# A vision tower on one core: norms of three layers moved into neighbouring stages, six attention loads per step in long rows, the last projection split by channels

## The chip, the core and the metric

The kernel runs on one core of one Trainium2 chip. A core has five engines with an instruction stream each: PE (TensorE, matrix products into PSUM), DVE (VectorE), ACT (ScalarE), POOL (GpSimd) and SP (SyncE, which here only issues DMAs and waits). They meet through semaphores. DMAs are carried by 16 DMA engines. The metric is the device time of one execution in microseconds; lower is better.

## What is computed

The input is an activation of 4 batches of 512 tokens with 256 channels (`B = 4`, `T = 512`, `C = 256`). Four layers follow, every branch on a layer norm of the running residual `h`:

```
h = token mixing of x
h = h + attention0(norm(h))      # sparse: 64 keys per query, 16 heads of 16
h = h + ffn0(norm(h))            # 4-bit weights, activations rounded to a grid
                                 # whose step is max|activation| over the whole tensor
h = h + attention1(norm(h)) ; h = h + mixture of experts(norm(h))
h = h + spin attention(norm(h)) ; h = h + ffn2(norm(h))
h = h + attention3(norm(h)) ; ...
```

Three places matter for the change. `ffn0` rounds its input by `round(x / scale)` with `scale = max|x| / 32767`, so the norm and its largest absolute value over all 2048 rows must be known before its first product. `attention3` begins with a norm of its own, with weights (`g_attn`, `b_attn`), on top of the layer's plain norm, so its input is a norm of a norm; then come causal attention, eight steps of an inertial recurrence and a GELU feed-forward. After that, the last branch leaves only its closing norm: it adds `norm(norm(h)) * ln_g + ln_b` to `h`, and that is the result.

## The kernel before

All of `h` lies in SBUF as 16 tiles of 128 tokens by 256 channels (four tiles are one batch). The program is a row of stages. Each stage is a `stage(...)` (L70) with its own semaphores, buffers and a block of instruction streams; at its end all engines meet, so nothing of the next stage starts before the last instruction of the one before. In the trace the names of tiles carry the stage: `f0n` norm of the first feed-forward layer, `f0u` its gate and up products, `i_n` the norm ahead of the third attention (named a3 in the code), `i_s` the recurrence, `i_f` the GELU layer, `l_n` the last norm.

The norm stages: `quantised_ffn` (L1355) opens `f0n`, in which VectorE does, batch after batch, the statistics of four tiles, ScalarE their roots, VectorE the normalised tiles into a buffer `x` and their maximum; then one all-reduce over partitions on POOL. `norm_all` (L1712) is `i_n`; it also loads the weights of the third attention and of the last layer. `last_norm` (L3166) is `l_n`; there VectorE, ScalarE and POOL share the work, and SP stores the result.

`attention` (L393) runs three times: a0 (sparse, adds into `h`), a1 (full, into a buffer `x` of its own) and a3 (causal, which also keeps its output as `ctx`). Each works in 16 steps (`CORE_STEPS`): 4 batches by 4 groups `g` of 4 heads. Queries and keys are split in three bf16 parts (high, middle, low), stored by SP to a DRAM scratch (`store`) and loaded back (`load`) as six slots of 16 partitions each, one slot per product of parts that is kept; the loads of step n + 3 are issued when step n - 1 has done its products. TensorE runs row maxima ahead of their use: `rows_ahead` computes score tiles six row tiles (`LEAD = 6`) before the step that uses them, and VectorE takes their maxima. `maxima_to_rows` transposes the maxima of a step, ScalarE copies them to bf16, POOL spreads them into the query rows (`spread_rows`, L1168), and only then can TensorE form that step's columns for the exponential. In the prologue the six tiles are four of step 0 and two of step 1, with `maxima_to_rows(Step(0))` behind all six:

```
for rho in range(LEAD):
    for j in range(GH):
        rows_ahead(0, rho - LEAD, j)
maxima_to_rows(Step(0))
```

The first row tile of each step waits for that step's loads:

```
if t == 0 and j == 0:
    pe.wait_ge(ld[x.g], 192 * x.b + 192)
```

The output projection of a batch is done in the steps of the next batch (g = 1 and 2): VectorE adds the bias to PSUM into a buffer `yb_` (L859), POOL adds that to the residual (`add_output`, L1181). The last batch's is done in a tail behind the last step. In `gelu_ffn` (L3075) VectorE adds each output tile from PSUM to `h` (L3163); TensorE works two PSUM banks ahead of it.

## Time and profile before

| what | us |
|---|---|
| median of 3 runs (2312.96 to 2315.4) | 2314.8 |
| the profiled execution | 2318.32 |
| its span | 2316.4 |
| PE busy | 1842.8 (80%) |
| DVE busy | 1463.6 (63%) |
| ACT busy | 846.5 (37%) |
| POOL busy | 291.5 (13%) |

The profile is of one execution; the little that lies between its span and its time is outside of the instructions. A share of the span is a mean over stages with different limits. The chain of waits reaches back only to the last barrier, so stages are read one by one: a window over a stage tells which engine is busy there, a timeline tells what the first instruction behind an idle stretch waited for. A row of the timeline has start, duration, engine, line, operation and tiles, and in brackets the idle time of that engine before it and what ended it.

### The profile page before, as it was taken

Reading aid. Unit: us, or ns where it says so; the run is one execution under the profiler, and the core shown is the slowest. Engines: PE = TensorE matmul, PEld = TensorE weight load, DVE = VectorE, ACT = ScalarE, POOL = GpSimd, SP = SyncE. Lnnn points to the kernel's source line nnn. Section 1 sums busy time; section 2 is a strip of 40 time slices with the busy share of each in tenths; the row PEclk is TensorE's granted clock in tenths of the full one; section 3 lists DMA queues with packets and bytes.
Section 4 is the critical chain, followed back from the end, with each engine's and each line's share of the span. In section 5 each row is a group of like instructions: output and inputs, shape, how many; then the busy total and the mean of one; then the engine's idle time right before and its main releaser. Section 6 shows DMA issues by size and latency. Waiting matters only on the chain. (4 is left out here: it accounts for less than half of the span.)

```text
span 2316.4 us, 24640 instructions
## 1 busy us (share of the span) xinstructions
PE 1842.8 (80%) x8481; PEld 1019.5 (44%) x8548; DVE 1463.6 (63%) x2747; ACT 846.5 (37%) x1504; POOL 291.5 (13%) x358
## 2 busy tenths in 40 slices
PE   7679998582388999858999787578848998899793
PEld 6435454241252333324455555346624554544463
DVE  5477775535857777458876373578776665499405
ACT  1245545245626666612110123311125555422320
POOL 2001112000001111220000000000003444200202
PEclk9889999796698999969999898889978999999797
DMA  6232220000016222000000100000035330000001
GB/s 209 48 76 69 67 57 16 1 0 0 10 60 164 72 69 55 1 0 0 1 1 0 52 3 0 0 1 0 1 109 97 78 88 22 1 0 0 1 0 37
DMA packets 88845, 85.01 MB, mean 37 GB/s; under 512 B 13701, under 2 KB 83859, under 8 KB 88468
## 3 DMA queue, kind: packets, MB, share of 16 engines
q1 hardware_dynamic: 87138, 79.25, 13.3%
q10 hardware_dynamic: 1586, 4.21, 0.6%
q8 instruction: 68, 1.11, 0.2%
q14 instruction: 53, 0.43, 0.1%
HBM read 62.44 MB, written 20.97 MB: 36 GB/s over the span
## 5 line engine op out<-in xcount | busy, mean ns | idle before, releaser
L1124 ACT ACTIVATE a_pt<-a_ps 128x512 f32<-128x512 f32 (+1 forms) x608 | 326.9, 579 | 269.8 <-PE a_ps L637 130.9
L884 DVE TENSOR_REDUCE a_nmf<-a_ps 128x2 f32<-128x1024 f32 (+2 forms) x224 | 253.9, 1145 | 93.6 <-PE a_ps L623 48.5
L620 PE MATMUL a_ps<-a_ks_,a_qs 96*128 96x512 bf16 (+3 forms) x768 | 256.5, 346 | 50.6 <-POOL a_qs L1168 11.7
L637 PE MATMUL a_ps<-a_qs,a_ks_ 128*128 128x512 bf16 (+3 forms) x712 | 230.3, 331 | 4.7 <-POOL a_qs L1168 3.3
L1928 PE MATMUL m_r_ps<-m_wq,m_r_xfb 128*128 128x512 f32 x384 | 179.3, 615 | 3.3 <-DVE m_r_prod L2265 3.3
L658 PE MATMUL a_ps<-a_pt,a_vsb 128*32 128x512 f32 (+3 forms) x1536 | 164.1, 499 | 7.2 <-POOL a_pt L1175 3.5
L637 PEld LDWEIGHTS a_ps<-a_qs,a_ks_ 128*128 128x128 bf16 x768 | 75.4, 99 | 188.2 <-ACT a_pt L1124 86.5
L1168 POOL COPY a_qs<-a_mrow 32x2048 bf16<-32x2048 bf16 x48 | 91.3, 1902 | 490.5 <-ACT a_mrow L1062 489.6
L874 DVE CUSTOM_DVE_ANT_0 a_ps<-a_ps,a_maskb 128x128 f32<-128x128 f32 (+3 forms) x256 | 119.1, 520 | 44.6 <-PE a_ps L620 34.9
L620 PEld LDWEIGHTS a_ps<-a_ks_,a_qs 96*128 96x128 bf16 x768 | 75.6, 100 | 117.4 <-DVE a_nmf L884 41.2
L2942 PE MATMUL i_s_ps<-i_s_xfb,i_wx 128*128 128x512 f32 x256 | 115.8, 595 | 0.0
L1928 PEld LDWEIGHTS m_r_ps<-m_wq,m_r_xfb 128*128 128x128 f32 x384 | 72.4, 196 | 85.5 <-issue 78.5
L1663 PE MATMUL f0d_ps<-f_down,f_U 128*128 128x256 f32 x192 | 43.5, 391 | 83.5 <-DVE f_U L1629 83.5
L548 PE MATMUL a_ps<-a_xfb,a_wqk 128*128 128x512 f32 x192 | 99.0, 654 | 13.1 <-DVE a_wks L955 6.0
L2265 DVE TENSOR_TENSOR m_r_prod<-m_r_ps,m_r_rwb 128x1024 f32<-128x1024 f32 x48 | 58.6, 1221 | 49.5 <-PE m_r_ps L1928 48.9
L640 PE MATMUL a_ps<-a_maskt,identb 128*128 128x512 bf16 (+3 forms) x256 | 77.1, 304 | 7.9 <-POOL a_qs L1168 6.5
L1663 PEld LDWEIGHTS f0d_ps<-f_down,f_U 128*128 128x128 f32 x192 | 37.7, 197 | 89.7 <-DVE f_U L1629 84.3
L3163 DVE TENSOR_TENSOR h<-h,i_f_ps 128x256 f32<-128x256 f32 x16 | 6.7, 421 | 104.2 <-PE i_f_ps L3103 104.2
L2942 PEld LDWEIGHTS i_s_ps<-i_s_xfb,i_wx 128*128 128x128 f32 x256 | 49.1, 192 | 51.2 <-issue 46.7
L803 DVE SCALAR_TENSOR_TENSOR a_rb<-a_ps,a_bqk,a_hib 128x512 f32<-128x512 f32 x48 | 35.9, 750 | 55.3 <-ACT a_hib L1040 43.7
L1175 POOL TENSOR_SCALAR_AFFINE_SELECT a_pt<-a_pt 128x256 f32<-128x256 f32 x128 | 55.7, 442 | 110.1 <-ACT a_pt L1124 109.1
L548 PEld LDWEIGHTS a_ps<-a_xfb,a_wqk 128*128 128x128 f32 x192 | 37.6, 209 | 56.4 <-issue 40.9
(465 smaller groups left out, 3551.3 us busy)
## 6 DMA issues: line engine op xcount, KB each, us to landing
a_qs<-a_scratch SPq DMA_DIRECT2D x288, 64.0 KB, 2.9
a_ks_<-a_scratch SPq DMA_DIRECT2D x288, 64.0 KB, 3.0
a_scratch<-a_hib SPq DMA_DIRECT2D x48, 128.0 KB, 1.8
a_scratch<-a_midb SPq DMA_DIRECT2D x48, 128.0 KB, 1.9
a_scratch<-a_lob SPq DMA_DIRECT2D x48, 128.0 KB, 1.8
tok_x1b<-in_xT SPq DMA_DIRECT2D x2, 2048.0 KB, 9.9
m_wq<-in_m_wqkv ACTq DMA_DIRECT2D x1, 3072.0 KB
tok_x0b<-in_xT SPq DMA_DIRECT2D x4, 512.0 KB, 7.8
```

Of the source, the lines that this page charges most:

```text
L548: mm = nc.tensor.matmul(s.ps[:, bank, :], w.wqk[:, i * 2 * C + m * P:i * 2 * C + (m + 1) * P], xf[:, i * T:(i + 1) * T], start=i == 0, sto ...
L620: mm = nc.tensor.matmul(s.ps[:, bank, o:o + W], qs[x.g][0:R, j * T + t * P:j * T + (t + 1) * P], ks[x.g][0:R, j * T:j * T + W], start=True ...
L637: mm = nc.tensor.matmul(s.ps[:, bank, o:o + W], ks[x.g][:, j * T + kt * P:j * T + (kt + 1) * P], qs[x.g][:, j * T + q0:(j + 1) * T], start ...
L640: mm = nc.tensor.matmul(s.ps[:, bank, o:o + W], c.identb[:, :], maskt[x.bp][:, kt * T + q0:(kt + 1) * T], start=False, stop=kt > 0)
L658: mm = nc.tensor.matmul(s.ps[32 * j:32 * j + 32, 7, q0:T], vs[x.par][:, (kt * GH + j) * 32:(kt * GH + j + 1) * 32], pt[kt % 2][:, j * T + ...
L874: one = nc.vector.tensor_tensor_reduce(scores, scores, m, 1.0, -3e38, ALU.add, ALU.max, nm[x.par][:, first + jj:first + jj + 1])
L884: nc.vector.tensor_reduce(nm[x.par][:, first:first + n_], scores, AX.X, ALU.max).then_inc(s["mx"], 1)
L1124: nc.scalar.activation(to, copy_rows(s.ps[:, bank, 0:heads * (T - q0)], T - q0), ACT.Exp).then_inc(s["ex"], 1)
L1168: nc.gpsimd.tensor_copy(copy_rows(qs[x.g][96:P, :], T), mrow[x.par][96:P, None, :].to_broadcast([32, GH, T])).then_inc(s["rp"], 1)
L1663: mm = nc.tensor.matmul(s.ps[:, t % 4, 0:C], ob[b % 2][:, i * T + j * P:i * T + (j + 1) * P], w.down[:, i * C:(i + 1) * C], start=i == 0, ...
L1928: mm = nc.tensor.matmul(s.ps[:, 4 + 2 * (n % 2) + u, :], xf[b % 2][:, i * T + j * P:i * T + (j + 1) * P], wq[:, i * 3 * EH + q * EH + u * ...
L2942: mm = nc.tensor.matmul(s.ps[:, 2 * b + m, :], wx[:, f * C + m * P:f * C + (m + 1) * P], xf[b][:, f * T:(f + 1) * T], start=m == 0 and f = ...
```

## The change

**Three norm stages go.** The first attention takes the norm of `ffn0` along (`then=n0`): in steps g = 3 of batches 1 to 3, at the end of each of the four row tiles, VectorE computes the statistics, the maximum and the minimum of one tile of the batch before; for the last batch it does so behind its output. The largest absolute normalised value then follows from these per row (`output_extremes`), one root on ScalarE and one all-reduce on POOL. `f0u` normalises each batch itself when it needs it. The third attention reads `h` itself and applies the two norms one after the other (`deviations`, `second_deviations`, `normalise_again`). Its weights are loaded one stage earlier; the nine weight loads of the last layer are issued by ScalarE in its step 1. The last norm moves into `gelu_ffn`: `norm_twice` works on units of 4, 4, 4, 2 and 2 tiles behind their output tiles on VectorE, two units' roots stand between GELUs of batches 2 and 3 on ScalarE, and SP stores unit by unit. At its head this stage does only four tiles' statistics before the first norm.

**Six loads.** The DRAM scratch is laid out as `[B, 3, 2, NG, D, GH, T]` (the weights' columns are permuted on the host), so that a partition's four heads are one row of 4 KB. A step has six loads in place of twelve, of three, two and one slots each for queries and keys.

**The output.** VectorE adds the projection from PSUM right into the residual; POOL has added the bias to it before (`add_bias`, steps g = 3). `yb_` and `add_output` go. The last batch's projection is done in two halves by channels: the first half's transposes, copy and products (`last_transposes(0)`, `last_output(0)`) stand in the last step, the second half in the tail. `maxima_to_rows(Step(0))` moves one row tile forward.

```diff
-            slots = [(0, 0), (0, 1), (1, 0), (0, 2), (2, 0), (1, 1)]
             def load(x):
...
-                for slot, (a_, b_) in enumerate(slots):
-                    for dst, q, m in ((qs, 0, a_), (ks, 1, b_)):
-                        part = scratch[x.b, m, q, x.g * GH * D:(x.g + 1) * GH * D]
-                        sp.dma_start(copy_rows(dst[x.g][D * slot:D * slot + D, :], T),
-                                     part.rearrange("(h d) n -> d h n", d=D)).then_inc(ld[x.g], 16)
+                for dst, q in ((qs, 0), (ks, 1)):
+                    for slot, first, count in ((0, 0, 3), (3, 1 - q, 2), (5, 2 * (1 - q), 1)):
+                        to = dst[x.g][D * slot:D * (slot + count), :]
+                        part = scratch[x.b, first:first + 1, q, x.g] if q == 0 else scratch[x.b, first:first + count, q, x.g]
+                        part = part.rearrange("m d h n -> m d (h n)")
+                        if q == 0:
+                            part = part.to_broadcast([count, D, GH * T])
+                        sp.dma_start(to, part).then_inc(ld[x.g], 16)
...
                     if t == 0 and j == 0:
-                        pe.wait_ge(ld[x.g], 192 * x.b + 192)
+                        pe.wait_ge(ld[x.g], 96 * (x.b + 1))
...
-            maxima_to_rows(Step(0))
+                if rho == TPB:
+                    maxima_to_rows(Step(0))
...
+                    if after is None and kt == 1:
+                        last_transposes(0)
+                    if after is None and kt == 2:
+                        last_output(0)
...
-            att_transposes(B - 1, 0)
-            att_transposes(B - 1, 1)
-            output(B - 1, 0)
-            output(B - 1, 1)
+            last_transposes(1)
+            last_output(1)
...
+                dve.wait_ge(s["pre"], 2 * b + i + 1)
+                if out_mode == "ctx":
+                    nc.vector.tensor_tensor(copy_rows(out_part(ctx_out, b, i), C), copy_rows(s.ps[:, bank, :], C),
+                                            w.bo[:, None, :].to_broadcast([P, 2, C]), ALU.add)
+                to = out_part(res, b, i)
+                nc.vector.tensor_tensor(to, to, s.ps[:, bank, :], ALU.add).then_inc(s["mx"], 1)
...
+            def output_stats(b, j):
...
+                nc.vector.bn_stats(s["hstt"][:, t * 6:t * 6 + 6], part)
+                nc.vector.tensor_reduce(s["top"][:, t:t + 1], part, AX.X, ALU.max)
+                one = nc.vector.tensor_reduce(s["bottom"][:, t:t + 1], part, AX.X, ALU.min)
...
+                if g == 3 and b:
+                    output_stats(b - 1, kt)
...
+                    if b >= 2 and m == 3:
+                        first_root(b - 2)
+                    if b >= 2 and m == 5:
+                        second_root(b - 2)
...
+                    if b == B - 1 and j % 2 == 1:
+                        dve.wait_ge(s["yd"], n + 1)
+                        norm_twice(B - 1 + j // 2)
+                if b < B - 1:
+                    dve.wait_ge(s["yd"], TPB * (b + 1))
+                    norm_twice(b)
```

Where the order of instructions moves, three places. First SP in the first attention, where the stores of the first batch end and the loads of its first step stand (`a_qs` queries, `a_ks_` keys; the last numbers are the shape of the written tile). Before, the last two rows come six times for a step:

```order
L495 DMA a_scratch<-a_hib 128x512
L495 DMA a_scratch<-a_midb 128x512
L495 DMA a_scratch<-a_lob 128x512
L488 DMA a_qs<-a_scratch 16x4x512
L488 DMA a_ks_<-a_scratch 16x4x512
```

and now:

```order
L497 DMA a_scratch<-a_lob 128x512
L490 DMA a_qs<-a_scratch 48x1x2048
L490 DMA a_qs<-a_scratch 32x1x2048
L490 DMA a_qs<-a_scratch 16x2048
L490 DMA a_ks_<-a_scratch 48x1x2048
L490 DMA a_ks_<-a_scratch 32x1x2048
L490 DMA a_ks_<-a_scratch 16x2048
```

Twelve transfers of 16 partitions by four short rows have become six of 48, 32 and 16 partitions by one long row; the read side of the long ones begins with a dimension of 3 or 2.

Next PE in the prologue of the second attention (`a_mtb` holds the maxima that `maxima_to_rows` transposes). Before:

```order
L539 MATMUL a_ps<-ident,a_x 128x128 x8
L548 MATMUL a_ps<-a_xfb,a_wqk 128x512 x8
L620 MATMUL a_ps<-a_ks_,a_qs 128x512 x24
L667 MATMUL a_ps<-identb,a_mtb 32x128 x4
L637 MATMUL a_ps<-a_qs,a_ks_ 128x512
```

and now:

```order
L540 MATMUL a_ps<-ident,a_x 128x128 x8
L549 MATMUL a_ps<-a_xfb,a_wqk 128x512 x8
L644 MATMUL a_ps<-a_ks_,a_qs 128x512 x20
L691 MATMUL a_ps<-identb,a_mtb 32x128 x4
L644 MATMUL a_ps<-a_ks_,a_qs 128x512 x4
L661 MATMUL a_ps<-a_qs,a_ks_ 128x512
```

Of the 24 row products, 16 belong to step 0 and 8 to step 1; the transposes moved ahead of the last four, and stay behind the first four of step 1.

Last DVE at the end of `gelu_ffn`. Before, the additions of all 16 output tiles stood in one row, and the norm in the next stage:

```order
L3156 TENSOR_TENSOR i_x<-i_x,i_b 128x1024 x4
L3163 TENSOR_TENSOR h<-h,i_f_ps 128x256 x16
L75 UNCONDITIONAL_BRANCH
L3181 UNCONDITIONAL_BRANCH
L3185 BN_STATS l_n_stt<-h 128x6 x16
L3188 BN_AGGR l_n_mv<-l_n_stt 128x2 x16
```

and now, from behind the additions of batch 2 to the first two of batch 3:

```order
L3317 BN_STATS i_f_stt<-h 128x6 x4
L3320 BN_AGGR i_f_mv<-i_f_stt 128x2 x4
L3328 RECIPROCAL i_f_lr<-i_f_l 128x4
L3330 TENSOR_TENSOR i_f_l<-i_f_mv,i_f_lr 128x4
L3331 TENSOR_TENSOR i_f_l<-i_f_l,i_f_lr 128x4
L3334 RECIPROCAL i_f_lr<-i_f_l 128x4
L3335 TENSOR_TENSOR i_f_lr<-i_f_lr 128x4
L3337 TENSOR_SCALAR i_xs<-h,i_f_mv,i_f_lr 128x256 x4
L3342 TENSOR_TENSOR i_xs<-i_xs,i_f_g 128x1024
L3343 TENSOR_TENSOR i_xs<-i_xs,i_f_b 128x1024
L3344 TENSOR_TENSOR i_xs<-i_xs,h 128x1024
L3368 TENSOR_TENSOR h<-h,i_f_ps 128x256 x2
```

A whole unit of the norm now stands between two additions for which TensorE's banks wait.

## Rows read from the trace of the kernel before

**Rows 1.** Windows by stage: length, busy time (count) of each engine, granted clock, DMA.

```profile
411.20:434.60 23.40, 0.00 (x0) 0.00 (x0) 20.38 (x63) 2.44 (x5) 0.38 (x1) 0.51 0.00 1
1682.20:1699.50 17.30, 0.00 (x0) 0.00 (x0) 13.41 (x53) 2.46 (x5) 0.54 (x1) 0.57 0.66 214
2151.60:2160.30 8.70, 0.00 (x0) 0.00 (x0) 8.14 (x38) 1.59 (x2) 0.00 (x0) 0.50 0.00 1
2160.30:2279.60 119.30, 116.74 (x416) 77.54 (x416) 15.10 (x32) 28.83 (x41) 12.45 (x4) 0.98 0.00 0
2279.90:2316.40 36.50, 0.00 (x0) 0.00 (x0) 26.76 (x61) 1.90 (x3) 12.11 (x6) 0.53 0.17 58
```

**Rows 2.** Timeline from the first attention's tail through f0n into f0u.

```profile
405.06 3.72 PE L606 MATMUL a_ps<-a_wo,a_afb 128*128 128x256 f32 x16 [0.24 <-ACT a_afb L1055]
...
409.59 1.26 POOL L1181 TENSOR_TENSOR h<-h,a_yb_ 128x512 f32<-128x512 f32 x1 [0.41 <-DVE a_yb_ L859]
...
413.59 1.38 DVE L1226 TENSOR_SCALAR f_x<-h,f0n_mv,f0n_rsv 128x256 f32<-128x256 f32 x4
415.01 1.22 DVE L1405 TENSOR_REDUCE f0n_mx<-f_x 128x1 f32<-128x1024 f32 x1
...
434.60 0.69 PE L1480 MATMUL f0u_ps<-ident,f0u_xi 128*128 128x128 f32 x2 [25.82 <-DVE f0u_xi L1381]
```

**Rows 3.** Windows over two steps g = 3 of the first attention (batches 1, 2).

```profile
268.61:285.83 17.22, 16.68 (x97) 7.86 (x97) 12.25 (x42) 10.08 (x20) 2.56 (x2) 1.00 0.46 115
340.51:352.50 11.99, 11.19 (x95) 5.76 (x96) 8.68 (x37) 6.89 (x14) 2.29 (x3) 1.00 0.25 68
```

**Rows 4.** DMA view: whole run; then 1690.5 to 1694; then 2275 to 2316.4.

```profile
a_qs<-a_scratch SPq DMA_DIRECT2D x288, 64.0 KB, 2.9
...
q1 hardware_dynamic: 492, 1.11, 93.1%
...
DMA packets 2117, 2.11 MB, mean 51 GB/s; under 512 B 66, under 2 KB 2116, under 8 KB 2116
...
result<-h SPq DMA_DIRECT2D x4, 512.0 KB, 2.9
l_g<-in_l_g SPq DMA_DIRECT2D x1, 1.0 KB
```

**Rows 5.** Timelines of the second attention's prologue, the third's, and one later step.

```profile
687.97 0.33 SPq L488 DMA_DIRECT2D a_qs<-a_scratch  x1
...
711.04 0.61 PE L667 MATMUL a_ps<-identb,a_mtb 128*32 128x128 bf16 x4
...
1729.00 0.33 SPq L488 DMA_DIRECT2D a_qs<-a_scratch  x1
...
1736.40 0.43 SPq L488 DMA_DIRECT2D a_qs<-a_scratch  x1
...
1737.76 0.29 PE L620 MATMUL a_ps<-a_ks_,a_qs 96*128 96x128 bf16 x1 [3.88 <-DMA a_ks_<-a_scratch]
...
1747.44 0.61 PE L667 MATMUL a_ps<-identb,a_mtb 128*32 128x128 bf16 x4
...
1751.20 0.53 PE L620 MATMUL a_ps<-a_ks_,a_qs 96*128 96x384 bf16 x1 [3.15 <-POOL a_qs L1168]
...
1958.51 1.06 PE L637 MATMUL a_ps<-a_qs,a_ks_ 128*128 128x512 bf16 x2 [2.94 <-POOL a_qs L1168]
```

**Rows 6.** Timeline of ScalarE in the second attention, behind four DMA issues of its own.

```profile
733.29 2.06 ACT L1124 ACTIVATE a_pt<-a_ps 128x512 f32<-128x512 f32 x4 [1.50 <-PE a_ps L637]
```

**Rows 7.** Timeline of the last two stages.

```profile
2151.64 5.32 DVE L1695 BATCH_NORM_STATS2 i_f_stt<-i_x 128x6 f32<-128x256 f32 x16 [0.32 <-PEq L75]
...
2265.41 0.42 DVE L3163 TENSOR_TENSOR h<-h,i_f_ps 128x256 f32<-128x256 f32 x1 [3.03 <-PE i_f_ps L3103]
...
2279.92 1.28 ACT L3222 ACT_TABLE_LOAD   x1 [27.64 <-PEq L75]
...
2302.69 1.22 DVE L3203 TENSOR_TENSOR h<-h,l_x 128x1024 f32<-128x1024 f32 x1
```

## What the change should do to the time

> **What bounds the kernel now.** I read the table of windows by stage first. The kernel is a row of stages with a barrier between two of them, so a stage costs its own length. In the three norm stages TensorE does nothing: 0.00 us busy in 411.20–434.60, in 1682.20–1699.50 and in 2279.90–2316.40, while VectorE is busy 20.38 of 23.4, 13.41 of 17.3 and 26.76 of 36.5 us [rows 1]. Next door it is the other way round: in the last feed-forward stage TensorE is busy 116.74 of 119.3 us and VectorE 15.10 [rows 1]. So 77 us of the span are norms alone, and their neighbours have VectorE time to give. Then I read the timelines of the seams, windows over the steps of attention that receive work, and the DMA view for the loads. The profiled run took 2318.3 us (span 2316.4), the median is 2314.8; I take savings in the profile's time off the median.
>
> **First norm (f0n).** Before, the last POOL add ends at 410.85, then four rounds of statistics, normalisation (1.38 for four tiles) and a maximum (1.22) run, one all-reduce follows, and TensorE starts at 434.60 after 25.82 us idle [rows 2]. After, only the last batch's statistics stand behind the last add. The two POOL adds (1.26 each) go, so the last VectorE add ends near 409.5, where POOL took over at 409.59. Left to do: two tiles of statistics and two reductions each, 2 x 3 x 0.4 = 2.4 (0.4 is a third of 1.22, since a reduction of 1024 columns takes 1.22 and one of 256 cannot take more than that); aggregation 0.4; seven small operations, a root and the all-reduce, 3.5; barrier and scale 1.3; normalisation 1.38 and the two integer operations, 1.5. That is 420 against 434.6: **−14.5**. The other batches' statistics stand in steps g = 3 of the batches after: 4 x 3 x 0.4 + 0.4 = 5.2 us of VectorE each. The last such step has free VectorE; the two others have 12.25 busy of 17.22 and 8.68 of 11.99, under a TensorE busy 16.68 and 11.19 [rows 3]. That is room for 5.0 and 3.3, but VectorE's maxima are in TensorE's chain, so I charge 1.5 each, between 0 and 5.2. First norm: −14.5 + 3 = **−11.5** (−15 to −4).
>
> **Second norm (i_n).** The whole window of 17.3 goes [rows 1]. The attention's head gains a second root, a reciprocal and four fused multiplies in place of one gamma multiply, about 0.8 per batch for two batches: **−15.7** (−17 to −14). Its nine weight loads are now issued by ScalarE in step 1. Four such issues opened a ScalarE gap of 1.50 us in the second attention [rows 6]; nine would be 3.4 by that row, and TensorE sees a part of such a gap, or all of it: **+3** (0 to 5).
>
> **Last norm (l_n) and the head of i_f.** The head's 16 statistics (5.32, [rows 7]) become four (a quarter), ahead of a TensorE that is idle in 2151.60–2160.30 [rows 1]: with their aggregation that is **−4.9**. At the end, three of five units of the last norm still follow the add of batch 2's last tile (2265.41–2265.83 before, about 2261 after). A four-tile unit on VectorE is statistics and aggregation 1.8, normalisation 1.4 [rows 2], three passes of 1.22 [rows 7], and two roots with reciprocals and small products, which I put at 2.0: in sum 8.9. Tile 12's add waits for it, and TensorE, two PSUM banks ahead, stands about 2.8 us. Then the unit of tiles 12 and 13 takes 5.9, tile 15 is added at 2261 + 16.4, the last unit takes 5.9 and the store 2.9 [rows 4] and its issue: end at 2286.8, against 2316.4. With the 4.9 this is **−29.6** (−32 to −24). ScalarE's switches between Gelu and Sqrt in batches 2 and 3 (eight table loads of 1.28 us, [rows 7]) lie beside a ScalarE that is busy 28.83 of 119.3 [rows 1]; I cost them at nothing; without that cover they are 10 us.
> The Trainium skill, page "ScalarE: Activation LUTs", section "What ACT_TABLE_LOAD costs", counts 2.66 us for a switch with its drain. Eight would be an estimated 21 us of ScalarE, which the same idle time still holds; the sum does not change, the rival on stalls below would.
>
> **Attention's output and tail.** The residual add moves from POOL to VectorE reading PSUM, and POOL's copy of the row maxima no longer queues behind a POOL add: TensorE is idle 2.94 us before 1958.51 in the third attention [rows 5], and the POOL add (1.26 in [rows 2]) with its hand-over is in that. At two or three such steps, less an extra VectorE add per half, this comes to **−3** (−4 to 0). The last batch's projection split by channels moves half of the transposes and half of the projection (16 matmuls, 3.72 in [rows 2]) out of each tail: 1.9 and about 1 for transposes and copy, but the same work lengthens the last step by some 2. First attention's share is in the −14.5; the other two: **−1.5** (−4 to +1).
>
> **The loads: the term that decides.** Before, a step is twelve transfers of 64 KB, each 16 partitions by 4 rows of 1 KB, 2.9 us to land [rows 4], 0.43 us to issue [rows 5]. In the second and third attention TensorE waits for the first step's loads: 3.88 us before 1737.76, from an issue at 1729.00 [rows 5]. Six issues instead of twelve take 2.6 us off. Were that all, both prologues would gain some 2 us, and 1.1 in the third and 0.7 in the second from the row maxima that are sent off one tile earlier (TensorE idle 3.15 before 1751.20): −5.8.
> But the bytes are the same, and what carries them may not be. The new source patterns lead with the number of copies, 3 or 2, not with the 16 dimensions (48x1x2048, 32x1x2048 in the order). The trace shows that a transfer is not always dealt to all engines: between 2275 and 2316.4 there are four result stores and two one-row loads, and 66 small packets beside the data, 4 x 16 + 2 [rows 4]: a store of 128 rows closes with 16 such packets, a one-row load with one. So how a transfer is dealt hangs on its leading sizes. I take the new ones to run on 3 and 2 engines (and the 16-row ones on 16). Then the busiest engine carries for each step 16 rows of 4 KB from each of four loads and 1 from each of two: 66 rows. A 4 KB row costs 0.17 us: 1.11 MB took 93.1% of 16 engines in 3.5 us, 21 KB per us of engine or 0.19 us a row, with mixed rows [rows 4]; a little less for long rows alone. So a step's loads take that engine 11.2 us (10.5 to 12.7), where all engines would take 1.
> The rest is arithmetic. In the third attention step 0's loads land near 1729.0 + 1.4 + 11.2 = 1741.6 (1.4 is half of the 2.9, my estimate of what a landing has beside the bytes), step 1's at 1752.8. The row maxima's transposes (1747.44 before) now stand behind the first tile of step 1, so they start at 1752.8, not before: **+5.5** instead of −3.1, and +1 for loads 2 to 5, which follow on the same engine at 11 us each, the length of a short step (11.99 in [rows 3]). In the second: 687.97 + 1.4 + 22.4 = 711.8, where the transposes were at 711.04 [rows 5]: **+1**. The first attention wants its loads later and shows nothing. Later loads are issued three steps ahead, some 36 us by the shorter length of [rows 3], for 11 us of work: hidden.
> The Trainium skill, page "DMA: Bandwidth & Descriptors", section "Why a DMA increments its semaphore by 16 and not by 1", states this dealing as a rule: the number of engines is the largest up to 16 that divides the slowest dimension of both patterns. That gives 3 and 2 here, and the sum as taken, 2264; were all transfers dealt alike, it would be rival (a)'s. No run of the kernel before has a transfer between 1 and 16 to show it.
>
> **Sum.** −11.5 −15.7 +3 −29.6 −3 −1.5 +6.5 +1 = **−50.8**: 2314.8 − 50.8 = **2264** us.
>
> **Rivals.**
> (a) The loads run on all 16 engines. Then −5.8 stands in place of +7.5: 2264 − 13.3 = 2250.7. For it: the bytes need 1 us on 16 engines, and a transfer of 48 rows could be cut into 16. Against: the one-row packets. 0.25.
> (b) Hidden VectorE or ScalarE work is not hidden. Full price in the two g = 3 steps (+7.4), 5 more at the end of i_f, ScalarE's switches stalling Gelu by 3: 2264 + 15 = 2279. For it: VectorE already holds 12.25 of 17.22 and 8.68 of 11.99 us in those steps. Against: TensorE's own 16.68 and 11.19. 0.15.
> (c) Slower than before: each of the four long loads runs on one engine, the same one. Then it carries 48 + 32 + 48 + 32 + 2 = 162 rows, 27.5 us per step, against 11.99 and 17.22 in [rows 3]. The loads become the pace of every step: 48 x 27.5 = 1320 us, where 48 steps of the longer kind would be 827, so over 2750. It decides from about 100 rows on one engine, which is 17 us per step. For it: one-row loads do run on one engine. Against: 3 and 2 rows lead here. 0.03.
> (d) The stages go, but their idle time returns: barrier waits and DMA in the new places (the ScalarE issue at 5, landings late for the third attention's weights) leave half, near 2290. 0.05.
> (e) More than I sum. In the norm windows, where TensorE idles, the granted clock is 0.51 to 0.57, near its lower level of 1.2 GHz; in the last feed-forward stage it is 0.98, near 2.4 GHz [rows 1]. The missing 0.02 of 119.3 us there is some 5 us at the lower level behind the idle head. If shorter seams leave less of that, at four or five seams, and the loads run on 16 engines: 2241. 0.07.
> The forecast keeps 0.45.
>
> **Range.** 2243 to 2281: it takes in the forecast with its bounds, (a) and (b), and leaves out (c), (d) and most of (e). About 0.2%, 4.6 us, is what a measurement of this kernel can tell from no change. Faster by more: 0.95, slower by more: 0.04 ((c) and a part of (d)'s tail), between: 0.01.
>
> **What would show it.** In the changed kernel's trace: no stretch of more than 13 us without TensorE at f0n and i_n; TensorE starting about 10 us after the last projection of the first attention; the end some 26 us after batch 2's last tile in the last stage. For the loads: long a_qs transfers that land some 5 us or more after issue, TensorE waiting on DMA for step 1's loads in the third attention's prologue, with fewer than 16 small packets for each. Landings of 3 us would show (a), landings beyond 20 us in every step (c). The forecast is wrong if the steps g = 3 grow by more than 3 us, or if Gelu waits behind table loads.

## The result and the profile after

The changed kernel takes 2300.2 us (median of 5 runs, 2295.97 to 2304.29) against 2313.11 for the kernel before on the same chip (2309.93 to 2315.4): a ratio of 0.9946, with an interval of 0.9929 to 0.9963. It is faster by half a per cent, 13 us. The forecast was 2264 in 2243 to 2281: right in sign, above its range by 19 us. The profiled execution took 2302.82 us, with a span of 2301.1 and a mean granted clock of 0.908 (0.902 before).

The page of the changed kernel, first part (engine, busy us, share of the span, instructions):

```profile
span 2301.1 us, 24366 instructions
...
PE 1851.4 (80%) x8480; PEld 1020.7 (44%) x8548; DVE 1468.9 (64%) x2778; ACT 857.6 (37%) x1516; POOL 276.4 (12%) x354
```

Busy times hardly moved, as they should: work was displaced, not taken away. Where the 13 us come from is seen stage by stage. Windows of the changed kernel (columns as in [rows 1]) over the seam of f0n, f0u, the second attention (a1), the third (a3, now with i_n inside it) and the last stage (i_f with l_n inside it):

```profile
409.80:421.39 11.59, 0.40 (x1) 0.00 (x0) 8.97 (x32) 1.59 (x2) 0.38 (x1) 0.65 0.01 1
421.39:530.70 109.31, 93.94 (x224) 44.12 (x224) 41.36 (x68) 44.16 (x80) 0.67 (x2) 0.92 0.00 0
655.63:984.89 329.26, 284.49 (x1383) 109.27 (x1408) 220.46 (x297) 192.56 (x345) 49.59 (x48) 0.93 0.23 74
1681.82:1991.97 310.15, 239.11 (x1648) 127.68 (x1665) 181.65 (x294) 146.47 (x266) 103.17 (x178) 0.88 0.22 70
...
2164.13:2301.10 136.97, 119.57 (x416) 78.98 (x416) 55.67 (x158) 44.57 (x63) 12.34 (x6) 0.92 0.05 16
```

The same stretches of both traces, by the first and last instructions of the stages:

| stretch | before | after | difference | forecast |
|---|---|---|---|---|
| first attention and f0n, to f0u's first product | 357.8 | 345.2 | -12.6 | -11.5, tails apart |
| f0u from there | 104.4 | 109.3 | **+4.9** | 0 |
| second attention | 317.3 | 329.3 | **+12.0** | about -1 |
| i_n and third attention | 298.1 | 310.2 | **+12.0** | about -9 |
| i_f and l_n | 164.8 | 137.0 | -27.8 | -29.6 |
| the rest, mostly stages that the change does not touch | | | -3.7 | 0 |

Two of the three seams gave what was summed. The third, i_n, shows nothing, because what stands behind it grew; a1 and f0u grew as well. TensorE's timeline in the changed kernel shows where. The brackets hold the idle time and what ended it:

```profile
421.39 1.97 PE L1588 MATMUL f0u_ps<-ident,f0u_xi 128*128 128x128 f32 x8 [11.19 <-DVE f0u_xi L1507]
...
452.42 1.97 PE L1588 MATMUL f0u_ps<-ident,f0u_xi 128*128 128x128 f32 x8 [4.71 <-DVE f0u_xi L1507]
480.19 1.97 PE L1588 MATMUL f0u_ps<-ident,f0u_xi 128*128 128x128 f32 x8 [4.71 <-DVE f0u_xi L1507]
...
694.18 1.89 PE L644 MATMUL a_ps<-a_ks_,a_qs 96*128 96x512 bf16 x4 [6.76 <-DMA a_ks_<-a_scratch]
...
754.04 0.61 PE L644 MATMUL a_ps<-a_ks_,a_qs 96*128 96x512 bf16 x1 [4.99 <-DMA a_ks_<-a_scratch]
...
1727.09 0.29 PE L644 MATMUL a_ps<-a_ks_,a_qs 96*128 96x128 bf16 x1 [8.92 <-DMA a_ks_<-a_scratch]
...
1737.58 0.29 PE L644 MATMUL a_ps<-a_ks_,a_qs 96*128 96x128 bf16 x1 [3.52 <-DMA a_ks_<-a_scratch]
...
1778.39 0.61 PE L661 MATMUL a_ps<-a_qs,a_ks_ 128*128 128x512 bf16 x1 [16.59 <-ACT a_pt L1235]
```

Four idle stretches end with a DMA of queries or keys, and the longest of all, 16.59 us at 1778.39, with ScalarE. What ScalarE did meanwhile is in its own timeline of that step (ACTq rows are DMA issues; the second number is the time that the issue itself took):

```profile
1759.66 0.60 ACT L1235 ACTIVATE a_pt<-a_ps 128x512 f32<-128x512 f32 x1 [2.69 <-PE a_ps L661]
1759.68 0.26 ACTq L54 DMA_DIRECT2D i_b<-in_i_b  x1
...
1762.37 1.85 ACTq L54 DMA_DIRECT2D i_w<-in_i_w  x2
1764.26 12.62 ACTq L54 DMA_DIRECT2D i_bi<-in_i_binl  x1
1776.91 0.73 ACTq L54 DMA_DIRECT2D i_b<-in_i_b  x1
1777.74 2.06 ACT L1235 ACTIVATE a_pt<-a_ps 128x512 f32<-128x512 f32 x4 [17.48 <-issue]
```

The nine late weight loads hold ScalarE from 1759.68 to 1777.64. Eight of them take 0.26 to 0.93 us each; the one behind the two 1 MB loads of `i_w` takes 12.62 for 1 KB. The exponentials of the step wait behind it, and TensorE waits for them.

### The profile page after: what moved, and what is told of

It reads as the page before. It is cut to its first block and busy times, and to the rows that moved or that the text cites. A ratio compares the mean times of both kernels' runs of the same rounds, so it can differ in the third digit from the quotient of the medians.

```text
span 2301.1 us, 24366 instructions
## 1 busy us (share of the span) xinstructions
PE 1851.4 (80%) x8480; PEld 1020.7 (44%) x8548; DVE 1468.9 (64%) x2778; ACT 857.6 (37%) x1516; POOL 276.4 (12%) x354
## 3 DMA queue, kind: packets, MB, share of 16 engines
q1 hardware_dynamic: 49872, 76.59, 10.1%
## 5 line engine op out<-in xcount | busy, mean ns | idle before, releaser
L3240 PE MATMUL i_f_ps<-i_w,i_f_hid 128*128 128x256 f32 x256 | 57.7, 387 | 2.7 <-DVE h L3368 2.7
```

Of the source, the lines that this page charges most:

```text
L3240: mm = nc.tensor.matmul(to, hid[b % 2][:, i * T + j * P:i * T + (j + 1) * P], w2[:, i * C:(i + 1) * C], start=i == 0, stop=i == HT - 1)
```

## The experiments

The theory: the long loads run on few engines, and the missing 36 us are mostly theirs, directly (landings) and indirectly (issues that stand). The rivals: the stages' displaced work costs it; the long rows themselves do; ScalarE's issuing does, whatever the loads.

**1. All loads on 16 engines.** The changed kernel with twelve loads per step in place of six, each of 16 partitions by one row of 4 KB. Layout and row length stay, only the leading size becomes 16.

```diff
 for slot, first, count in ((0, 0, 3), (3, 1 - q, 2), (5, 2 * (1 - q), 1)):
-    to = dst[x.g][D * slot:D * (slot + count), :]
...
-    sp.dma_start(to, part).then_inc(ld[x.g], 16)
+    for m in range(count):
+        to = dst[x.g][D * (slot + m):D * (slot + m + 1), :]
+        part = scratch[x.b, first + (m if q else 0), q, x.g].rearrange("d h n -> d (h n)")
+        sp.dma_start(to, part).then_inc(ld[x.g], 16)
...
-    pe.wait_ge(ld[x.g], 96 * (x.b + 1))
+    pe.wait_ge(ld[x.g], 192 * (x.b + 1))
```

> The changed kernel with its six loads per step split into twelve of 16 partitions by one row of 4 KB, all with a leading size of 16; the late weights stay on ScalarE's queue in step 1 of the third attention. Theory (few engines: loads that lead with 3 or 2 are carried by 3 or 2 engines, and everything that shares those engines waits): the long steps of the second and third attention go (21.98 back to about 14.6, 30.17 to about 13), ScalarE's DMA issue that took 12.62 us takes under 3, the first step's loads land within 4 us of their last issue; 2300 - 33 = 2267 (2258 to 2277). Rival 1 (bulk: 2.6 MB of weights at once hold ScalarE's queue whatever the loads are): the 12.62 us stay, only the prologues and the second attention recover; about 2285. Rival 2 (the load shape does not matter): 2300, no change.

Measured: 2262.65 us (2255.54 to 2264.62), ratio 0.9789 (0.9767 to 0.9812). The six long loads cost 37.5 us by the medians, 36 by the two ratios. Windows of this kernel over the third step of a1, the second of a3, and f0u:

```profile
730.64:745.20 14.56, 13.64 (x86) 4.73 (x80) 12.66 (x16) 10.74 (x21) 2.29 (x2) 1.00 0.60 160
...
1725.02:1745.07 20.05, 12.95 (x98) 5.59 (x91) 9.90 (x15) 7.01 (x14) 5.45 (x10) 0.83 0.71 171
417.97:527.73 109.76, 94.43 (x224) 44.17 (x224) 41.36 (x68) 44.20 (x80) 0.67 (x2) 0.92 0.00 0
```

and the same two steps in the changed kernel:

```profile
740.16:762.14 21.98, 16.08 (x82) 4.89 (x80) 12.68 (x16) 10.87 (x21) 2.29 (x2) 0.84 0.34 119
...
1759.02:1789.19 30.17, 12.69 (x98) 5.60 (x91) 9.90 (x15) 7.01 (x14) 5.43 (x10) 0.72 0.44 118
```

and in the kernel before:

```profile
744.15:758.71 14.56, 13.65 (x86) 4.73 (x80) 12.67 (x16) 10.74 (x21) 2.29 (x2) 1.00 0.77 141
1765.25:1776.70 11.45, 10.38 (x98) 4.97 (x91) 9.23 (x13) 7.16 (x14) 5.38 (x10) 1.00 0.32 70
```

a1's step falls from 21.98 to 14.56, its length before. The 4.99 us that TensorE idled at 754.04 had cost 7.4: TensorE's own busy time is 16.08 instead of 13.64 at a granted clock of 0.84 instead of 1.00 in that window. a3's step falls from 30.17 to 20.05, not to the 11.45 of before. f0u stays at 109.8, so the loads have nothing to do with it.

The same issue on ScalarE in this kernel:

```profile
1728.86 3.66 ACTq L54 DMA_DIRECT2D i_bi<-in_i_binl  x1
...
1733.30 2.07 ACT L1233 ACTIVATE a_pt<-a_ps 128x512 f32<-128x512 f32 x4 [7.09 <-issue]
```

The same nine transfers in the same order on the same queue now stand for 3.66 us in place of 12.62.

**2. Half of it.** As 1, but only the query loads are split; the key loads stay long.

```diff
+    if q == 1:
+        to = dst[x.g][D * slot:D * (slot + count), :]
+        part = scratch[x.b, first:first + count, q, x.g].rearrange("m d h n -> m d (h n)")
+        sp.dma_start(to, part).then_inc(ld[x.g], 16)
+        continue
+    for m in range(count):
...
-    pe.wait_ge(ld[x.g], 96 * (x.b + 1))
+    pe.wait_ge(ld[x.g], 144 * (x.b + 1))
```

> The changed kernel with the query loads split into six of 16 partitions and the key loads left as three, two and one slots: nine loads per step, the busiest engine carries 6 + 16 + 16 + 1 = 39 rows of 4 KB instead of 66 (of 12 where all lead with 16). Few engines: about 6.4 us of that engine per step, so part of the stalls stays: 2270 to 2287, between e1_sixteen and 2300, nearer to e1_sixteen since the stalls are queues that vanish once there is slack. Rival 1: as e1_sixteen by its count, about 2285 both. Rival 2: 2300.

Measured: 2273.87 us (2271.75 to 2277.13), ratio 0.9835 (0.9811 to 0.9859), between the two. The count of packets tells how transfers are dealt. The DMA view of the whole run, for the changed kernel, for this one and for experiment 1:

```profile
DMA packets 54012, 84.97 MB, mean 37 GB/s; under 512 B 6517, under 2 KB 39811, under 8 KB 53636
```

```profile
DMA packets 57613, 85.00 MB, mean 37 GB/s; under 512 B 10117, under 2 KB 43411, under 8 KB 57236
```

```profile
DMA packets 61214, 85.02 MB, mean 38 GB/s; under 512 B 13717, under 2 KB 47011, under 8 KB 60836
```

A transfer closes with one small packet on each engine that carries it [rows 4]. Twelve transfers on 16 engines are 192 of them per step; long loads on 3, 2 and 16 engines, for queries and keys, are 2 x 21 = 42; and 48 x 150 = 7200, which is 13717 - 6517. With only the keys long it is 96 + 21 = 117 per step, and 48 x 75 = 3600 = 10117 - 6517. Both to the packet: a long load ran on as many engines as its leading dimension says.

**3. The loads alone.** The kernel before, with only the new scratch layout and the six long loads.

```diff
-                for slot, (a_, b_) in enumerate(slots):
...
+                for dst, q in ((qs, 0), (ks, 1)):
+                    for slot, first, count in ((0, 0, 3), (3, 1 - q, 2), (5, 2 * (1 - q), 1)):
...
-                        pe.wait_ge(ld[x.g], 192 * x.b + 192)
+                        pe.wait_ge(ld[x.g], 96 * (x.b + 1))
```

> The kernel before with nothing but the six long loads (scratch layout and permuted weight columns with them). Few engines: the second attention loses what it lost in the changed kernel, some 10 to 12 us (late prologue, and the step behind the 4 MB of the mixture's weights), the third some 8 to 10 by its prologue, the first 0 to 3; ScalarE issues no late weights there, so no block: 2313 + 20 = 2333 (2325 to 2340). Rival 1: the loads alone cost nothing, 2308 to 2316. Rival 2: 2308 to 2313, six issues fewer.

Measured: 2337.1 us (2332.84 to 2346.66), ratio 1.0122 (1.0091 to 1.0153): slower by 25 us with no stage moved. TensorE's waits in the second attention's prologue, its third step, and the third attention's prologue:

```profile
696.29 1.89 PE L622 MATMUL a_ps<-a_ks_,a_qs 96*128 96x512 bf16 x4 [7.93 <-DMA a_ks_<-a_scratch]
...
757.42 0.61 PE L622 MATMUL a_ps<-a_ks_,a_qs 96*128 96x512 bf16 x1 [3.90 <-DMA a_ks_<-a_scratch]
...
1743.64 0.29 PE L622 MATMUL a_ps<-a_ks_,a_qs 96*128 96x128 bf16 x1 [9.68 <-DMA a_ks_<-a_scratch]
1754.13 0.29 PE L622 MATMUL a_ps<-a_ks_,a_qs 96*128 96x128 bf16 x1 [3.53 <-DMA a_ks_<-a_scratch]
```

They are the waits of the changed kernel, at the same places. So they come from the loads, and not from what else was moved. One step of a3 (b = 1, g = 2) took 25.56 here against 21.29 before; that has no counterpart in the changed kernel (18.97), and it is not a wait for loads: POOL's first addition of that stage starts 10.2 us after POOL's last instruction, 6.7 in the kernel before, and TensorE waits 6.2 us for POOL. Some 4 of the 25 us are therefore not the loads'.

**4. Short rows on 16 engines.** As 1, with rows of 1 KB again.

```diff
-    to = dst[x.g][D * (slot + m):D * (slot + m + 1), :]
-    part = scratch[x.b, first + (m if q else 0), q, x.g].rearrange("d h n -> d (h n)")
+    to = copy_rows(dst[x.g][D * (slot + m):D * (slot + m + 1), :], T)
+    part = scratch[x.b, first + (m if q else 0), q, x.g]
```

> As e1_sixteen, but each load again written as 16 partitions by 4 rows of 1 KB (the shape of before, from the new scratch layout). If only the dealing over engines counts: as e1_sixteen within 4 us. If a long row by itself is worth something (a 1 KB row costs more than a quarter of a 4 KB row): slower than e1_sixteen by 2 to 6 us, in the prologues.

Measured: 2257.07 us (2253.63 to 2272.59), ratio 0.9785 (0.9744 to 0.9825), against 0.9789 for experiment 1. The length of a row, by itself, makes no difference that can be measured here (the interval is 9 us to either side; from the stage's start to the spread of the first row maxima, a1 and a3 take the same in both traces to 0.1 us); the number of engines does.

**5. The late weights issued by SP.** As 1, and the nine weight loads go from ScalarE's step 1 to SP's.

```diff
+                if twice and n == 1:
+                    more.load(sp)
...
-                if n == 1 and more is not None:
+                if n == 1 and more is not None and not twice:
                     more.load(act)
```

> e1_sixteen with the nine late weight loads of the third attention issued by SP (behind the loads of step 4) instead of ScalarE. In e1_sixteen's trace ScalarE spends 7.4 us in step 1 on these issues and TensorE is idle 6.20 us there, waiting for an exponential. If ScalarE's issuing is the cost: step 1 goes from 20.05 to about 13, 2262 - 7 = 2255; SP's own loads for steps 5 and 6 come later by as much and have three steps of time. If the bulk of the weights on the DMA engines is the cost: TensorE then waits for the loads of a step instead, step 1 or 2 stays long, no change from e1_sixteen.

Measured: 2250.1 us (2244.97 to 2258.18), ratio 0.973 (0.970 to 0.976). The window of a3's second step in this kernel:

```profile
1731.28:1742.72 11.44, 10.67 (x98) 4.94 (x91) 9.90 (x15) 6.70 (x14) 5.40 (x10) 1.00 0.50 150
```

It is back at its length of before, from 20.05. So ScalarE's issuing costs 8.6 us in this step even when all loads run on 16 engines. The medians differ by 12.5, and the intervals leave room for either.

**6. The late weights issued by SP, long loads kept.** The edit of 5 alone, on the changed kernel.

> The changed kernel with its six long loads kept and the late weights issued by SP instead of ScalarE. If the long loads cost most by filling the queues of a few engines so that ScalarE's issue stood 12.62 us behind them: ScalarE is free, step 1 of the third attention falls from 30.17 to 14 to 18; SP then stands instead and the next loads come later, so 5 to 10 us of the 17 come back as waits for loads in steps 2 to 5: 2300 - 10 = 2290 (2284 to 2296). If the weights' bulk itself is the cost, no change: 2297 to 2303.

Measured: 2283.76 us (2278.87 to 2288.98), ratio 0.9872 (0.9847 to 0.9897). The windows of the third step of a1 and the second of a3:

```profile
739.52:761.36 21.84, 16.09 (x82) 4.89 (x80) 12.68 (x16) 10.87 (x21) 2.29 (x3) 0.84 0.32 116
1759.74:1772.01 12.27, 11.50 (x106) 5.44 (x105) 10.54 (x16) 6.70 (x14) 5.41 (x10) 1.00 0.38 110
```

a3's step falls from 30.17 to 12.27, a1's stays at 21.8. The two causes separate: ScalarE's standing issues are worth 16 us of the changed kernel's time (2300.2 to 2283.76), the late landings are what is left. SP can stand in its queue without holding anything up at once; ScalarE cannot. The 1 KB load that stood for 12.62 us on ScalarE stands for 4.97 on SP here, and for 1.24 in experiment 5. The loads that were expected to come late for it in steps 2 to 5 did not: steps 3 and 4 of a3 are 3.9 us longer than in the changed kernel, but TensorE waits there for POOL (4.4 us) and for no load.

Between experiments 5 and 6 only the loads differ: 33.7 us. So most of what the long loads cost does not come by way of ScalarE.

**7. f0u's order.** As 1, and VectorE prepares the input of batch b + 2 in the middle of batch b's row of maxima, where it prepared b + 1 ahead of them.

```diff
                     front(0)
+                    front(1)
                     for b in range(B):
-                        if b + 1 < B:
-                            front(b + 1)
                         for m in range(2 * FT):
+                            if m == 4 and b + 2 < B:
+                                front(b + 2)
```

> e1_sixteen with the normalisation and rounding of batches 2 and 3 in f0u moved on VectorE's stream into the middle of the maxima of the batch two before, instead of behind all of them. In the changed kernel TensorE is idle 4.71 us twice in f0u before such a batch, 3.29 us before the change; f0u from its first product to its end is 109.25 us, against 104.44. If the moved normalisation in TensorE's way is what made f0u longer: both gaps fall to about 1.5 and f0u to 102 or 103, 2262 - 6 = 2256. If f0u is longer for another reason (the granted clock, the start), the gaps go and f0u keeps most of its length: 2259 to 2262.

Measured: 2255.09 us (2251.32 to 2259.01), ratio 0.9746 (0.9724 to 0.9768). The window over f0u, and TensorE's two longest waits there that were 4.70 in experiment 1:

```profile
417.29:517.31 100.02, 89.65 (x224) 41.44 (x224) 40.91 (x68) 44.20 (x80) 0.68 (x2) 0.97 0.00 0
...
445.81 1.07 PE L1587 MATMUL f0u_ps<-ident,f0u_xi 128*128 128x128 f32 x8 [2.23 <-ACT f0u_xfb L1565]
469.72 1.06 PE L1587 MATMUL f0u_ps<-ident,f0u_xi 128*128 128x128 f32 x8 [2.23 <-ACT f0u_xfb L1565]
```

f0u takes 100.0 instead of 109.8, 4.4 less than before the change: the waits are no longer for VectorE. In the kernel before the same two were

```profile
464.75 1.10 PE L1480 MATMUL f0u_ps<-ident,f0u_xi 128*128 128x128 f32 x8 [3.29 <-DVE f0u_xi L1381]
489.74 1.64 PE L1480 MATMUL f0u_ps<-ident,f0u_xi 128*128 128x128 f32 x8 [3.29 <-DVE f0u_xi L1381]
```

so f0u already waited for VectorE, and the four normalisations (1.38 us) that the change put in front of each conversion lengthened those waits by 1.42.

**8. Both.** Experiments 5 and 7 together.

> e6_late_by_sync and e7_front_mid together. If their costs lie in different stages they add: 2262 - 13 = 2249 (2244 to 2255).

Measured: 2239.81 us (2231.39 to 2250.43), ratio 0.9688 (0.9648 to 0.9727). That is 4 us under the range expected; the parts do not hide each other.

**9. POOL started early.** As 8, with POOL's two bias additions of batch 0 moved into the prologue. In the changed kernel the first of them in a3 starts late, and a3's step g = 3 of batch 0 has grown (16.56 before, 18.90 after).

```diff
             pool.wait_ge(s["wb"], w.spreads)
+            add_bias(0, 0)
+            add_bias(0, 1)
+            pool.wait_ge(s["pre"], 2)
             spread_rows(Step(0))
...
-                    if kt < 2 and x_.g == 3:
+                    if kt < 2 and x_.g == 3 and x_.b:
                         add_bias(x_.b, kt)
```

> e9_both with POOL's two bias additions of batch 0 in each attention moved from step 3 into the prologue, where POOL is idle some 44 us. In the traces so far the first POOL tensor addition of each attention starts 6.9 to 7.8 us after POOL's last instruction although nothing in the program holds it; in the third attention TensorE is idle 4.5 us there, behind the masks that POOL makes after it. If that start-up is a cost of the first such instruction of a stage, it is paid in the prologue instead: step 3 of the third attention 19.62 to about 16.5, 2240 - 3 = 2237 (2233 to 2240), and no such gap later. If it belongs to the place, the gap comes back at batch 1 and the time stays within 2 us.

Measured: 2244.37 us (2240.16 to 2246.29), ratio 0.9708 (0.9692 to 0.9723). The step falls from 19.62 to 16.56 as expected, the total does not: no gain of 3 us is there, the intervals of 8 and 9 overlap. The first addition of a3 in the changed kernel, and in this one:

```profile
1816.21 1.25 POOL L1299 TENSOR_TENSOR i_x<-i_x,a_rows 128x512 f32<-128x512 f32 x1 [7.13 <-PE a_ps L661]
```

```profile
1669.64 2.48 POOL L1299 TENSOR_TENSOR i_x<-i_x,a_rows 128x512 f32<-128x512 f32 x2 [7.52 <-issue]
```

The start of some 7 us moved with the addition. Why the total does not fall is shown in part. From a stage's start to the spread of its first row maxima the attentions take 67.7, 49.0 and 50.3 us here, against 64.0, 47.7 and 49.9 in experiment 8. The first of these differences tells nothing, since the first attention's prologue varies by as much among the traces without this edit (63 to 67 us). The second attention's does: all others with loads on 16 engines agree with experiment 8 to 0.1 us, and its step 0 is 1.1 us longer too (15.54 for 14.39). So 2.4 us are paid back there; the rest is open.

**10. The last projection whole.** As 8, with the split of the last batch's projection undone.

```diff
-                    if after is None and kt == 1:
-                        last_transposes(0)
-                    if after is None and kt == 2:
-                        last_output(0)
...
-            last_transposes(1)
-            last_output(1)
+            att_transposes(B - 1, 0)
+            att_transposes(B - 1, 1)
+            output(B - 1, 0)
+            output(B - 1, 1)
...
```

> e9_both with the split of the last batch's projection undone in all three attentions: both halves of transposes, copies and products in the tail as before the change. By the forecast's term (-1.5 for two attentions, and about as much of the first one's) the tails grow by about 3 us each and the last steps shrink by about 2: 2240 + 2 (0 to +5). If the last step hides all of the moved work: +6 to +9. If the split costs: below 2240.

Measured: 2236.71 us (2234.71 to 2239.41), ratio 0.9677 (0.9662 to 0.9691), against 0.9688 (0.9648 to 0.9727) with the split. The split is worth nothing that these runs can tell. This is the fastest version measured, 3.2% below the kernel before; experiment 8 is within its interval.

## Why the prediction was wrong, step by step

**Right: the seams.** f0n was put at -11.5 and gave -12.6: TensorE idles 11.19 us at 421.39 where it idled 25.82 [rows 2], and the two g = 3 steps of [rows 3] grew from 17.22 and 11.99 to 17.94 and 12.20. The step behind each grew too, from 17.68 to 19.03 and from 11.98 to 12.54, so the work displaced there costs 2.8, for the +3 that was charged. The end of the last stage was put at -29.6 and gave -27.8. The row of TensorE that waits for the unit of the norm, and the head, in the changed kernel:

```profile
2168.06 1.97 PE L1900 MATMUL i_f_ps<-ident,i_xs 128*128 128x128 f32 x8 [6.66 <-DVE i_xs L2990]
...
2283.54 4.73 PE L3240 MATMUL i_f_ps<-i_w,i_f_hid 128*128 128x256 f32 x13 [2.66 <-DVE h L3368]
```

In the kernel before, the head's row was

```profile
2160.33 0.90 PE L1792 MATMUL i_f_ps<-ident,i_xs 128*128 128x128 f32 x3 [11.45 <-DVE i_xs L2875]
```

The stall in the last batch was said to be 2.8 and is 2.66; the head's idle time, 11.45 before, is 6.66 (-4.8, said -4.9); the last unit and the store end 26.7 us after batch 2's last tile (said: some 26). Switches of ScalarE's table are covered, as costed, though there are ten where eight were counted; the groups of table loads in the last stage (line, count, busy us, mean ns) are

```profile
L3305 ACT ACT_TABLE_LOAD x5 | 6.4, 1283 | 0.1
L3276 ACT ACT_TABLE_LOAD x3 | 3.8, 1283 | 0.1
L3282 ACT ACT_TABLE_LOAD x2 | 2.6, 1283 | 0.0
```

and TensorE's waits for ScalarE are 2.1 us in the whole stage. The Trainium skill, page "ScalarE: Activation LUTs", section "What ACT_TABLE_LOAD costs", counts 2.66 us for a switch with its drain. The trace does not agree: the load takes 1.28, as in [rows 7], and the activations on both sides follow within 0.02 (one ends at 2223.89, the load begins at 2223.90, the next starts at 2225.20), so a switch is 1.3 us here. ScalarE is busy 44.57 us of 136.97 in that stage, so nothing turns on the difference.

**Right: i_n.** It was put at -15.7, with -3.1 more in the prologue were the loads on all engines. From the start of i_n to the spread of a3's first row maxima the kernel before takes 68.5 us and experiment 1, which has those loads, 49.5: -19.0, against -18.8. The changed kernel takes 60.0, so its long loads give back 10.6 of it, where the prediction gave back 8.6.

**Right: the mechanism of the loads.** The long loads run on 3 and 2 engines; the packets show it to the unit. The Trainium skill, page "DMA: Bandwidth & Descriptors", section "Why a DMA increments its semaphore by 16 and not by 1", has the rule (the largest number up to 16 that divides the slowest dimension of both patterns), and these counts agree with it, for both kinds of load. TensorE waits for step 1's loads in a3's prologue, 3.52 us at 1737.58, because the transposes of the maxima stand behind them, as forecast.

**Wrong: the size of that term.** Against loads on 16 engines, the prediction charged 13.3 us (2264 against rival (a)'s 2250.7). It is 37.5 (2300.2 against 2262.65). Step by step, from the traces of the changed kernel and of experiment 1:

| place (steps counted from 0) | long loads cost | the prediction had |
|---|---|---|
| a1, prologue and step 0 | 5.7 + 0.8 | 3.7 (+1 for -2.7) |
| a1, step 2 | 7.4 | nothing: "hidden" |
| a3, prologue and step 0 | 10.6 + 3.5 | 9.6 (+6.5 for -3.1) |
| a3, step 1 (ScalarE's issues) | 10.1 | nothing |

These are 38.1 in sum. The two traced executions differ by 47.3, more than the medians; the other 9 us lie where TensorE waits for no load, such as a step of a0 that takes 23.38 us in one trace (granted clock 0.87) and 20.60 in the other (1.00), as single steps of a0 do in other traces too.

In the prologues the term was only too small: by the events of their semaphores in the trace, the first step's loads have all landed 13.8 us (a1) and 15.9 us (a3) after their first issue, for the 12.6 that was taken. The step that failed is "Later loads are issued three steps ahead, some 36 us ..., for 11 us of work: hidden". Two things in it were wrong.

The lead is not three steps. `rows_ahead` wants a step's loads six row tiles before that step, which is in the middle of the second step behind their issue. The loads that TensorE waits for at 754.04 are those of a1's step 4, whose issue SP begins at

```profile
727.00 1.83 SPq L490 DMA_DIRECT2D a_qs<-a_scratch  x3
```

TensorE is ready for them at 749.05: the lead is 22 us. They have landed at 754.0, 27.0 us after their first issue. Undisturbed that would still have been in time: behind the prologues, the loads of a step have all landed 13.3 to 14.7 us after their first issue wherever no bulk load is on its way. With the 36 us of the prediction, 27.0 would have been in time as well.

And the loads are not alone on their engines; the prediction counted the attention's own only. In a1 the mixture's 4 MB of weights, which ScalarE issues at 728.32 and 728.78, run on the same engines at that time. The DMA view of 735 to 755 in the changed kernel (queue, packets, MB, share of 16 engines):

```profile
DMA packets 1452, 3.97 MB, mean 199 GB/s; under 512 B 85, under 2 KB 1076, under 8 KB 1279
...
q10 hardware_dynamic: 1192, 3.12, 46.4%
q1 hardware_dynamic: 258, 0.83, 11.8%
```

q10, ScalarE's queue, moves 3.12 MB there. The few engines that carry the rows of q1 share their time with it; TensorE waits 4.99 us at 754.04. In experiment 1 the same step's loads land 17.4 us after their first issue, where others mostly take 7 to 8, and that is inside the lead: the step keeps its 14.56. That it is the 4 MB that delay them rests on this coincidence in both traces (the only other step of experiment 1 that stands out so, 13.2 us, has the 2 MB of `i_w` beside it); no run moved the mixture's weights away.

**Wrong: ScalarE's issues, "+3 (0 to 5)".** They were priced by the four issues ahead of [rows 6], a gap of 1.50 us. Here one of the nine stands for 12.62 us behind two loads of 1 MB. Against the kernel before, a3's step 1 grew by 18.7 (11.45 to 30.17); 8.6 of that remain with loads on 16 engines (20.05 in experiment 1 against 11.44 in 5), and nearly all of it goes when SP issues them (11.44 and 12.27 in experiments 5 and 6). That the standing issue waits for room in its queue, on the engines that the long rows hold, fits 12.62 against 3.66 with nothing else changed; how a queue fills was not measured by itself.

**Missed: f0u.** The prediction followed f0n to f0u's first product and stopped. Each later batch is now normalised there too, ahead of its conversion, on an engine that TensorE already waited for: two waits from 3.29 to 4.71, and a stage that is 4.9 us longer at a granted clock of 0.92, where it was 0.95. Another order of the same work takes the growth away, and 4.4 us more (experiment 7).

**Nothing in sum: the attention's output, -3.** In a3 steps 5 to 14 take 3.8 us less than before, the size that was forecast. But steps 2 to 4 take 3.9 more, 2.3 of them in step 3 (g = 3 of batch 0), where POOL's late first addition now stands. In a1 the steps behind step 2 take the same as before to 0.1 us in sum.

**Nothing to tell: the split projection, -1.5.** Experiment 10 can't tell it from zero.

**The sum again.** 2264, with 24.2 for the loads (37.5 for 13.3), 5.6 for ScalarE's issues with loads on 16 engines (8.6 for 3) and 4.9 for f0u, is 2298.7; measured 2300.2. In the same way rival (a)'s 2250.7 with the last two becomes 2261.2, and experiment 1, which is that rival, gave 2262.65. That both close to 1.5 us is in part luck: the -3 of the attention's output stands in both and did not come, and stages that no edit touches differ by as much from run to run. Rival (c) did not come: the steps are not paced by their loads. Of rival (b) one part came, in f0u, where it was not looked for. Rival (d), 2290 at a chance of 0.05, came nearest: the idle time did return through DMA in the new places, by ScalarE's issue at more than its 5 us, and by late loads of queries and keys rather than of weights.

Open remain differences of 2 to 4 us between stages that no edit touches: the stage of the router (m_r) takes 340.0 us before, 337.3 after, 335.9 in experiment 1 and 341.8 in experiment 7.

## What to carry to other kernels

Give a DMA a leading dimension that all engines can share, before making its rows long: here twelve transfers over 16 engines beat six over 3, 2 and 16 by 37.5 us, and row length alone gave nothing that could be measured. Count the lead of a prefetch to the first instruction that reads it (22 us here, not three steps), ask which other queue's bulk load is on the same engines in that time, and let an engine off the critical path issue bulk loads, since an issue can stand. When work is moved out of a seam, follow it to the end of the stage that receives it: if the other engine waited for the receiver before, what is added there is paid again in every round (1.42 us twice in f0u).

## What the hardware showed that was not expected

- A DMA issue is not a fixed price: the same 1 KB load took 12.62 us to issue on ScalarE with long rows on few engines, and 3.66 with all rows spread; on SP it took 4.97 and 1.24.
- A TensorE gap costs more than its length: 4.99 us in a1's step 2 lengthened it by 7.4, with a granted clock of 0.84 where it was 1.00.
- POOL stands idle for some 7 us before its first tensor-tensor addition in an attention (7.13 and 7.52 in the rows above, the latter with nothing that the profile shows to wait for), in all twelve traces and in both places where that addition was put; most lie between 6.6 and 7.8 us, and the longest is the 10.2 of experiment 3. Its cause was not looked into.
